# Gated delta-rule sweep: a lagged report of free output buffers, and late keys made before the second state update

### What is the reference?

```python
def step(S, x):
    qt, kt, vt, bt, gt = x
    S = S * jnp.exp(gt)[..., None, None]
    kv = jnp.einsum('bhk,ebhkv->ebhv', kt, S)
    delta = (vt[None] - kv) * bt[..., None]
    S = S + kt[None, :, :, :, None] * delta[..., None, :]
    ot = jnp.einsum('bhk,ebhkv->ebhv', qt * scale, S)
    return (S, ot)
S0 = jnp.zeros((E, Bs, H, DK, DV), jnp.float32)
_, o = jax.lax.scan(step, S0, xs)
...
core = jnp.einsum('ble,eblhv->blhv', w_full, o)
```

### What was edited?

SyncE no longer waits, right after it has issued a step's two output transfers, for these transfers to land. Ahead of the issue it waits for the transfers of the step before, from the other buffer, and reports that one free. At step 2 there is nothing to report (`left=False`), so steps 2 and 3 are taken out of the loop. On VectorE the late keys `kd` of chunk n are made between `take(1)` and `advance(1)`, where they came after `advance(1)`.

```diff
-                def step(i, u, m, b, d, more):
+                def step(i, u, m, b, d, more, left=True):
                     n = i * 2 + u
                     if more:
 ...
                         hold(sp, K, kd_ready, n + 1)
                         load(n + 2, u)
+                    if d and b and left:
+
+                        sp.wait_ge(o_out[1 - u], (i if u else i - 1) * 32)
+                        sp.nop().then_inc(o_free, 1)
                     if d:
                         hold(sp, K, oready, n + 1)
                         for s in range(2):
                             sp.dma_start(orows[bass.ds(n * CH - 2 * CH + SUB * s, SUB), :], O[u][halfs[1 - s]]).then_inc(o_out[u], 16)
-                    if d and b:
-                        sp.wait_ge(o_out[u], i * 32)
-                        sp.nop().then_inc(o_free, 1)
                     if m and b:
                         hold(sp, K, ofull, n)
                         load_q(n + 1, 1 - u)
 ...
                 step(0, 0, True, False, False, True)
                 step(0, 1, True, True, False, True)
+                step(1, 0, True, True, True, True, False)
+                step(1, 1, True, True, True, True)
                 for n in range(NGR):
-                    lo = 1 if n == 0 else 0
+                    lo = 2 if n == 0 else 0
 ...
                     if b:
                         advance(0)
                         take(1)
-                        advance(1)
                     if m:
 
                         dve.wait_ge(c_in[u], (i + 1) * 16)
                         dve.tensor_tensor(kd[u][:], heads(comp[u][:, 0:D]), wide(g.rest[:, bass.ds(n, 1), :]), ALU.mult).then_inc(kd_ready, 1)
+                    if b:
+                        advance(1)
```

### Where does the old version spend its time?

The page is one execution under the profiler, slowest core; times in us unless marked ns, Lnnn a source line. Parts: engine busy times, 40 slices in busy tenths (PEclk is TensorE's granted clock), DMA queues, the critical chain, the costliest instruction groups (busy, mean ns, idle before and its releaser), DMA issues. The chain is left out here.

```text
span 6995.2 us, 147292 instructions
## 1 busy us (share of the span) xinstructions
PE 6099.6 (87%) x47474; PEld 3595.3 (51%) x47474; DVE 3840.7 (55%) x9991; ACT 2148.7 (31%) x4278; POOL 2373.7 (34%) x1494
## 2 busy tenths in 40 slices
PE   4998999999865999899998788788888888887999
PEld 1443444444322444434443555577778777775444
DVE  3775444554343455476666577454545454555555
ACT  1332111111111222211111555454545454552222
POOL 2552000000086000022222388474747556103431
PEclk8999999999987999999999899898988899998999
DMA  8876444443178677445554888746464555545664
GB/s 218 175 172 158 131 119 124 124 119 107 53 152 162 170 190 192 144 167 173 177 176 158 294 283 281 215 131 170 132 173 133 158 147 142 148 133 159 187 176 130
DMA packets 841839, 1145.67 MB, mean 164 GB/s; under 512 B 439761, under 2 KB 496121, under 8 KB 839114
## 3 DMA queue, kind: packets, MB, share of 16 engines
q1 hardware_dynamic: 617498, 803.25, 40.7%
q0 software_dynamic: 220576, 318.70, 17.4%
q10 hardware_dynamic: 3600, 22.06, 1.1%
HBM read 635.73 MB, written 507.21 MB: 163 GB/s over the span
## 5 line engine op out<-in xcount | busy, mean ns | idle before, releaser
L1568 PE MATMUL e_proj<-e_w,e_feat 128*125 128x512 f32 x1920 | 830.5, 596 | 32.9 <-DMA e_feat<-h3T 17.0
L1568 PEld LDWEIGHTS e_proj<-e_w,e_feat 128*125 128x125 f32 x1920 | 362.4, 189 | 499.8 <-issue 482.8
L2239 PE MATMUL c_banks<-c_X,c_td 128*128 128x128 f32 x2560 | 416.0, 330 | 129.7 <-POOLq L2140 128.7
L2357 DVE SCALAR_TENSOR_TENSOR c_S<-c_S,kg_total,c_sg 128x64 f32<-128x64 f32 x1280 | 273.9, 276 | 462.5 <-PE c_sg L2227 462.5
L1951 POOL TENSOR_TENSOR kg_inverse<-kg_inverse,kg_tmp 128x480 f32<-128x480 f32 (+31 forms) x186 | 489.9, 2634 | 28.3 <-issue 2.9
L1949 POOL TENSOR_TENSOR kg_tmp<-kg_blocks,kg_inverse 128x480 f32<-128x480 f32 (+31 forms) x186 | 442.6, 2380 | 52.8 <-issue 28.2
L2239 PEld LDWEIGHTS c_banks<-c_X,c_td 128*128 128x128 f32 x2560 | 382.3, 237 | 148.5 <-issue 142.6
L2139 POOL TENSOR_TENSOR c_X<-c_comp,kg_gamma 128x512 f32<-128x512 f32 x160 | 169.5, 1059 | 822.2 <-DMA c_comp<-rows 795.1
L2349 DVE TENSOR_TENSOR c_U<-c_uw,c_us 64x512 f32<-64x512 f32 x320 | 219.2, 685 | 384.8 <-PE c_us L2216 384.6
L1605 POOL DMA_INDIRECT rows<-e_row,e_ix x160 | 225.4, 1408 | 602.1 <-issue 337.4
L2216 PE MATMUL c_us<-c_S,c_wq 64*128 64x64 f32 x5120 | 388.0, 294 | 10.7 <-issue 9.8
(11 more groups left out here) (374 smaller groups left out, 11536.8 us busy)
## 6 DMA issues: line engine op xcount, KB each, us to landing
f_comp<-rows SPq DMA_DIRECT2D x160, 516.0 KB
c_comp<-rows SPq DMA_DIRECT2D x160, 516.0 KB
table<-k_zero POOLq DMA_DIRECT2D x42, 1024.0 KB, 6.7
bk<-f_pk SPq DMA_DIRECT2D x160, 256.0 KB
aq<-f_pq SPq DMA_DIRECT2D x160, 256.0 KB
c_X<-rows SPq DMA_DIRECT2D x160, 256.0 KB
c_qk<-aq SPq DMA_DIRECT2D x160, 256.0 KB
orows<-c_O SPq DMA_DIRECT2D x320, 128.0 KB, 3.7
```

Source lines behind the costliest of these rows:

```text
L1568: m = pe.matmul(proj[g % 2][j][:], feat[u][:, k, g * R:(g + 1) * R], wt[:, j, k, :], start=(k == 0), stop=(k == KC - 1))
L2239: mm = pe.matmul(yb[j][:, h, :], td[u][:, 4 * j + h, :], X[u][:, 4 * j + h, :], start=True, stop=True)
L2357: dve.scalar_tensor_tensor(S[1 - s][:, p, :], S[s][:, p, :], g.total[:, bass.ds(r * 8 + s * 4 + p, 1)], sg[:, s, p, :], ALU.mult, ALU.add) ...
```

### How fast was the old version?

| what | value |
|---|---|
| time, median of 3 runs (lowest, highest) | 6984.58 us (6977.8, 6997.93) |
| the profiled execution's own time | 6996.85 us |
| its span | 6995.2 us |
| mean granted TensorE clock, share of full speed | 0.933 |
| PE busy over the span | 6099.6 us, 87% |
| DVE / ACT / POOL busy over the span | 55% / 31% / 34% |
| L2139 POOL c_X (keys scaled), mean of one | 1059 ns |
| L1949 and L1951 POOL (inverses), mean of one | 2380 and 2634 ns |
| orows<-c_O, 128 KB, two per step, from issue to landing | 3.7 us |

### What was predicted before the run?

SyncE's loop paced the recurrence, with TensorE the next limit. Of 260 us TensorE idle, some 30 (issue gaps), about 30 (GpSimd) and 20 to 40 us (group borders) stay: about 175 us gained, 6810 us, range 6725 to 6905.

### Did it help?

The edit saved 4.0% of the run time.

The kernel takes 6701.73 us (median of 3 runs, 6700.17 to 6714.55) where it took 6984.58 us: 282.85 us less, ratio 0.9597 with a 95% interval of 0.9568 to 0.9626. The profiled execution's span is 6698.6 us; its mean granted TensorE clock is 0.954, before 0.933.

A forecast was written before the change was run, and what follows sets the result against it.

The forecast's parts named there:

- this wait, 3.85 us in the step it read: SyncE's loop, landing of its own step's output transfers: without it the loop falls from 11.84 to about 8.0 us.
- The keys: VectorE's late keys before the second state update: comp load some 2 us earlier, update 0.3 to 0.6 us later, counted nothing.
- The sum goes by TensorE's idle time, since its busy time stays: TensorE in the recurrence: 1838 - 1578 = 260 us idle, less what is left over, gives about 175 us gained.
- up to 400 us: The recurrence's gain if every step took TensorE's 8.94 us without a data wait.
- a denser TensorE might be granted less still: TensorE's clock: part of the stage runs at a lower one, and fewer pauses may lower it further; no size given.
- about 30 us were left for GpSimd: Idle time kept where GpSimd's share of a step, up to about 10 us with the keys, is longer than 9 us.
- The way to the other side: VectorE's O waits for SyncE's report; 0.5 us late every step gives 7065 us; chance of slower 0.03.

### Why the forecast had the way and the cause right and the size too small

**The main cause: SyncE no longer sits out the landing of the transfers it has just issued.** The prediction said that this wait, 3.85 us in the step it read, sat in SyncE's serial loop and paced the sweep. It did. In the kernel before SyncE waited 548.4 us in all for these landings, and with the change 3.8 us. From one load of the query products (c_qk), which SyncE issues once a step, to the next the median fell from 11.41 to 9.41 us. From the first of these loads to the last it is 293 us less, with spans that differ by 296.6 us. The changed kernel with that single wait put back took 6969.99 us, 0.9966 of the kernel before, where the whole change has 0.9607 on a rerun; 0.3 of the 3.9 points are not explained by it.

**The keys.** The prediction counted nothing for making the late keys before the second state update, since TensorE would be in its output products meanwhile. The size held: with SyncE's part alone the kernel took 6711.72 us (ratio 0.9609), with the keys alone 6988.51 us (1.0003). The reason did not hold in full: TensorE's wait for the second update grew from 1.0 to 51.4 us in all. With the keys in their old place and the rest of the change kept, that wait is 11.5 us, while TensorE's waits for GpSimd's X and for VectorE's U are longer instead, and the time is the same.

**The step that failed: "The sum goes by TensorE's idle time, since its busy time stays".** TensorE's idle time in the sweep was forecast to fall by about 175 us and fell by 158 (270 to 112). But the busy time, which was to stay, fell by 137 us, from 1595.0 to 1458.3 us for the same instructions. Together that is 295 us in the two profiled executions. Hence 283 us measured for the whole kernel against 175 forecast, a time of 6701.73 us against 6810 us, below the range of 6725 to 6905 us. The prediction had named up to 400 us, by steps of 8.94 us, and set it aside because part of the stage ran at a lower clock and a denser TensorE might be granted less still. It was the other way about: the sweep's granted clock rose from 0.88 to 0.97. Two runs show that filling TensorE's pauses raises the clock without the change. With five added products per step in the kernel before, the clock was 0.91 and the kernel's own products took 119 us less; with twelve it was 0.97, and the mean of the value product (`c_banks<-c_X,c_td`) fell from 330 to 275 ns. How far the clock falls does not follow from the total of idle time: with the landing wait put back into the changed kernel TensorE idled for 200 us of the same 1865 us, less than the 270 before, at a clock of 0.84.

That the idle part came so close is partly luck. The largest wait that was left, 51.4 us for the second state update, stood at nothing in the forecast, while TensorE's wait for GpSimd's X came to 13.5 us, where about 30 us were left for GpSimd.

**How the sum should have gone.** Busy time recorded at half clock between pauses is no floor. With the five added products TensorE did more work and the kernel took 6993.96 us, ratio 1.0001: what the low clock cost had been covered by SyncE's loop all along. The floor was the step without a pause at full clock, 8.94 us from one second state read to the next in the kernel before. In the last group, where GpSimd has little to do, most steps are indeed 9.0 to 9.2 us now. What keeps the gain below 400 us lies in the other steps: 23 steps of more than 11 us, most of them at the borders of the groups of 32 chunks, take together 86 us above 9.0 us each, and all others 32 us.

**The way to the other side** was that VectorE's O would wait for a report given only one step before. In the changed kernel that wait came to 12.7 us in 3 places. The transfers that the report asks for are a step old and had landed by then: SyncE waited for them 3.8 us in 2 steps. VectorE's wait for the report grew to 219.1 us only when the landing wait was put back, and even then the kernel was not slower than before.

### What carries over to other kernels?

When one engine issues all transfers in a fixed order, measure its loop from one issue to the same issue a step later, and ask of every wait in it whether the thing waited for was started in the same step; here the report of the step before cost next to nothing, as there was a second buffer. When a pacing wait goes away, size the gain by an unpaused step of the next engine, less what the steps that are long for another reason keep, and not by its busy time, which may hold work at half clock. Filling TensorE's pauses raised the clock in both runs that did it and shortened the time in neither, since SyncE's loop or the added work itself set it.

### What did the runs show of the hardware?

**The clock falls after pauses.** Stretches of 5 us of the kernel before, at a group border (columns as above):

```profile
4800.00:4805.00 5.00, 0.37 (x7) 0.23 (x5) 2.06 (x3) 0.00 (x0) 0.82 (x1) 0.94 0.83 228
4805.00:4810.00 5.00, 5.00 (x44) 4.65 (x44) 0.85 (x4) 1.65 (x4) 1.12 (x2) 0.71 0.76 166
4810.00:4815.00 5.00, 4.79 (x146) 4.30 (x146) 2.92 (x7) 4.16 (x10) 0.00 (x0) 1.00 0.85 240
```

TensorE was busy for 0.37 of 5 us, then the clock fell from 0.94 to 0.71 of full speed as a mean of the stretch (its two levels are 1.2 and 2.4 GHz, 0.5 and 1.0 here), with 5.00 us busy for 44 instructions; after that stretch of steady work it was back at 1.00. The first products after the pause of 4.63 us took 3.43 us, where the same 16 take 2.05 us at full clock (at 5405.76 us of this trace):

```profile
4804.94 3.43 PE L2239 MATMUL c_banks<-c_X,c_td 128*128 128x128 f32 x16 [4.63 <-POOLq L2140]
```

The Trainium skill, TensorE: Matmul & The Clock Gate, section HAM oscillation — how this bites in real kernels, tells of a kernel whose waits for data between groups of products bring the array back to half clock each time. The traces here agree that pauses bring the clock down, 0.88 in the sweep with them and 0.97 without most of them, but not that each one does: from 5400 to 5435 us of the kernel before TensorE was idle for 5.7 us in all, and the clock stayed at 1.00. One of these stretches:

```profile
5415.00:5420.00 5.00, 3.62 (x49) 3.30 (x48) 2.06 (x3) 1.19 (x2) 3.90 (x2) 1.00 0.35 95
```

**A VectorE product of two SBUF operands takes longer beside GpSimd.** One step after the change, all engines' timeline:

```profile
5303.34 3.60 POOL L1949 TENSOR_TENSOR kg_tmp<-kg_blocks,kg_inverse 128x1920 f32<-128x1920 f32 x1 [0.18 <-issue]
5303.70 0.69 DVE L2352 TENSOR_TENSOR c_U<-c_uw,c_us 64x512 f32<-64x512 f32 x1 [0.88 <-PE c_us L2219]
...
5305.03 2.45 DVE L2376 TENSOR_TENSOR c_kd<-c_comp,kg_rest 128x512 f32<-128x512 f32 x1
```

The keys take 0.67 us where GpSimd is idle (at 6012.26 us of this trace) and 2.45 us here; they end at 5307.48, 0.54 us after the GpSimd instruction (5306.94). The sum that reads one operand from PSUM (L2352), during the same GpSimd instruction, took its usual 0.69 us. The Trainium skill, SBUF — State Buffer, section SBUF: two separate sides, has it that VectorE, with two SBUF inputs against a GpSimd operation that reads SBUF, and GpSimd hold a shared pair of ports exclusively for a whole instruction. That fits these rows. The forecast had the early keys hold up the second update by 0.3 to 0.6 us; the mean of the keys is 1445 ns after and 836 ns before. It is 1947 ns with the keys back behind the update, beside the same GpSimd work, and the time is the same.
